# Four graph-attention layers: the sum over a tile's neighbours on VectorE in place of TensorE, in layers 0 to 2

### What does this kernel compute?

```python
h = maximum(layernorm(x), 0); x = x + gat(h, adj, W0, a0)        # layer 0: 4 heads, elu at the end
h = maximum(layernorm(x), 0); x = x + h@W1 + att(h, adj) @ h     # layer 1: 1 head
h = maximum(layernorm(x), 0); x = x + gat2(h, adj, weights, ...) # layer 2: 4 heads
h = maximum(layernorm(x), 0); x = x + qkv_attention(h, adj.T)    # layer 3: queries, keys, values
# gat: Wh = h @ W
#      e[i,j,h] = leaky_relu(s_i[i,h] + s_j[j,h]), -inf where adj[i,j] == 0
#      out[i]   = elu(sum over j of softmax_j(e)[i,j,h] * Wh[j,h,:])
```

### What does the change do?

In layers 0 to 2 VectorE weighs all positions of a tile in one pass, and then adds the upper half of the positions to the lower half, in place in the ring, until two are left, whose sum goes to an SBUF buffer and releases what waited for TensorE's sum. TensorE only transposes and projects in these layers. In layer 0 the scores of a tile are made in its own turn, as in layers 1 and 2. Layer 3 is as before.

```diff
     def total_y(self, L, n):
-        return self.bank(2 + n % 2, 0, D)
+        return self.half[:, n % 2, :] if L.n < 3 else self.bank(2 + n % 2, 0, D)
...
     def act_layer(self, e, L):
...
         for n in range(T):
-            if l > 1 or n == 0 or n >= AHEAD:
-                self.act_exp(e, L, n)
-            if l == 1 and n + 1 < AHEAD:
-                self.act_exp(e, L, n + 1)
+            if n and l == 1:
+                self.act_below(e, n - 1)
+            self.act_exp(e, L, n)
...
-            if n and l == 1:
-                self.act_below(e, n - 1)
...
+    def vec_sum(self, e, L, n):
+
+        vs, g, p = self.vs, self.rows(L, n)[:, :, 0:D], self.scores(L, n)[1]
+        c = KS[L.order[n]] + 1
         if L.n == 1:
             e.wait_ge(self.p_ok, T + n + 1)
         else:
             e.wait_ge(self.normal, self.normals(L, n))
+        v = g.rearrange("p k (h d) -> p k h d", h=L.heads)
+        e.tensor_tensor(v, v, wide(p, 3, L.hd), ALU.mult).then_inc(self.v)
+        while c > 2:
+            e.wait_ge(self.v, vs.up())
+            h = c // 2
+            e.tensor_tensor(g[:, 0:h, :], g[:, 0:h, :], g[:, c - h:c, :], ALU.add).then_inc(self.v)
+            c -= h
+        e.wait_ge(self.v, vs.up())
+        e.tensor_tensor(self.half[:, n % 2, :], g[:, 0, :], g[:, 1, :], ALU.add).then_inc(self.agg)
...
     def vec_layer(self, e, L):
...
         for n in range(T):
-            if L.n or n == 0 or n >= AHEAD:
-                self.vec_scores(e, L, n)
-            if L.n == 0 and (n == 0 or n >= AHEAD):
+            self.vec_scores(e, L, n)
+            if L.n == 0:
                 self.vec_places(e, n)
-            if L.n == 0 and n + 1 < AHEAD:
-                self.vec_scores(e, L, n + 1)
-                self.vec_places(e, n + 1)
             if L.n == 1:
                 self.vec_mutual(e, n)
-            if n and (L.n or n >= AHEAD):
+            if n:
                 self.vec_finish(e, L, n - 1)
                 self.vec_stats(e, l, n - 1)
             self.vec_normal(e, L, n)
-            self.vec_weigh(e, L, n)
-            if n and L.n == 0 and n < AHEAD:
-                self.vec_finish(e, L, n - 1)
-                self.vec_stats(e, l, n - 1)
+            self.vec_sum(e, L, n)
...
     def pe_layer(self, e, L):
...
         for n in range(T):
-            self.pe_sum(e, L, n)
-            if n and l == 1:
-                self.pe_hidden(e, l, n - 1)
-            if n and l < 4:
-                self.pe_project(e, l, n - 1)
-        if l < 4:
-            self.pe_hidden(e, l, T - 1)
-            self.pe_project(e, l, T - 1)
+            if l < 4:
+                self.pe_hidden(e, l, n)
+                self.pe_project(e, l, n)
+            else:
+                self.pe_sum(e, n)
```

More of the change, by code:

```diff
@@ L30 @@
 LAST = 14
-AHEAD = 28
 DIRECT = 7
@@ L564, in asked_for, with total_y @@
         return self.bank(4 if n % 2 == 0 else 6, 0, D)
-    def total_y(self, n):
-        return self.bank(2 + n % 2, 0, D)
+    def total_y(self, L, n):
+        return self.half[:, n % 2, :] if L.n < 3 else self.bank(2 + n % 2, 0, D)
     def landed(self, L, n):
@@ L947, in act_below @@
         e.wait_ge(self.agg, n + 1)
-        e.activation(em, self.total_y(n), ACT.Relu, scale=-1.0).then_inc(self.ex_in)
+        e.activation(em, self.total_y(LAYERS[0], n), ACT.Relu, scale=-1.0).then_inc(self.ex_in)
         e.wait_ge(self.ex_in, n + 1)
@@ L1388, in partial @@
         return self.half[:, n % 2, :]
-    def vec_weigh(self, e, L, n):
-        H, v0 = L.heads, D if L.n == 3 else 0
-        p, parts = self.scores(L, n)[1], self.pieces(L, n)
+    def vec_sum(self, e, L, n):
+        vs, g, p = self.vs, self.rows(L, n)[:, :, 0:D], self.scores(L, n)[1]
+        c = KS[L.order[n]] + 1
         if L.n == 1:
@@ L1397, in vec_weigh @@
             e.wait_ge(self.normal, self.normals(L, n))
+        v = g.rearrange("p k (h d) -> p k h d", h=L.heads)
[7 more added lines that the diff above has]
+        e.tensor_tensor(self.half[:, n % 2, :], g[:, 0, :], g[:, 1, :], ALU.add).then_inc(self.agg)
+    def vec_weigh(self, e, n):
+        L = LAYERS[3]
+        p, parts = self.scores(L, n)[1], self.pieces(L, n)
+        e.wait_ge(self.normal, self.normals(L, n))
         for a, b in parts:
-            g = self.rows(L, n)[:, a:b, v0:v0 + D].rearrange("p k (h d) -> p k h d", h=H)
+            g = self.rows(L, n)[:, a:b, D:2 * D].rearrange("p k (h d) -> p k h d", h=4)
             if (a, b) == parts[-1] and self.halved(L, n):
@@ L1402, in vec_weigh @@
                 e.wait_ge(self.v, self.vs.up())
-                e.tensor_reduce(self.partial(n), self.rows(L, n)[:, a:b, v0:v0 + D].rearrange("p k d -> p d k"), AX,
+                e.tensor_reduce(self.partial(n), self.rows(L, n)[:, a:b, D:2 * D].rearrange("p k d -> p d k"), AX,
                                 ALU.add).then_inc(self.weighed)
@@ L1410, in vec_finish @@
         vs, t = self.vs, L.order[n]
-        x, y = self.xs[:, t, :], self.total_y(n)
+        x, y = self.xs[:, t, :], self.total_y(L, n)
         e.wait_ge(self.agg, T * L.n + n + 1)
@@ L1473, in vec_last @@
                 self.vec_normal(e, L, n - 1)
-                self.vec_weigh(e, L, n - 1)
+                self.vec_weigh(e, n - 1)
             if n > 1:
@@ L1477, in vec_last @@
         self.vec_normal(e, L, T - 1)
-        self.vec_weigh(e, L, T - 1)
+        self.vec_weigh(e, T - 1)
         self.vec_finish(e, L, T - 2)
@@ L1583, in pe_project, with pe_sum @@
         x.then_inc(self.projected)
-    def pe_sum(self, e, L, n):
-        g, y, g0 = self.rows(L, n), self.total_y(n), T * L.n + n
-        v0, b = D if L.n == 3 else 0, KS[L.order[n]] + 1
+    def pe_sum(self, e, n):
+        L = LAYERS[3]
+        g, y, b = self.rows(L, n), self.total_y(L, n), KS[L.order[n]] + 1
         parts = self.pieces(L, n)
-        if g0 > 1:
-            e.wait_ge(self.x_new, g0 - 1)
+        e.wait_ge(self.x_new, 3 * T + n - 1)
         for i, (a, c) in enumerate(parts):
-            e.wait_ge(self.weighed, 2 * g0 + (i + 1) * (2 // len(parts)))
+            e.wait_ge(self.weighed, 2 * n + (i + 1) * (2 // len(parts)))
             whole = i == 1 and self.halved(L, n)
             for k in range(a, a + 1 if whole else c):
[L1596 to L1603, removed]
+                v = self.partial(n) if whole else g[:, k, D:2 * D]
+                e.matmul(y, self.ident[:], v, start=(k == SPARED), stop=False)
+        e.wait_ge(self.spared, n + 1)
+        for k in range(SPARED):
+            x = e.matmul(y, self.ident[:], g[:, k, D:2 * D], start=False, stop=(k == SPARED - 1))
         x.then_inc(self.agg)
```

### What does the profiler show before the change?

One profiled execution on the slowest core, in us unless ns is written; L12 is line 12 of the kernel. 1 busy time (PEld: TensorE's weight loads), 2 busy tenths in 40 slices (PEclk: granted clock), 3 DMA queues, 4 the chain that ended last, 5 costly groups with the idle time before them and its releaser, 6 DMA issues.

```text
span 1785.9 us, 15694 instructions
## 1 busy us (share of the span) xinstructions
PE 991.4 (56%) x4123; PEld 692.6 (39%) x4124; DVE 1115.1 (62%) x2523; ACT 635.6 (36%) x2069; POOL 1114.5 (62%) x1201
## 2 busy tenths in 40 slices
PE   2656500456677643766778147888885415345364
PEld 1444300334455422544555134555542314234243
DVE  1887661978767636965456288554441939668674
ACT  5787600123334420222233124334443314333343
POOL 1000067777777567777777777777745574777774
PEclk9655555677888765878899579889997756767677
DMA  9999679444555445544555555555546584777773
GB/s 350 384 384 382 214 239 221 122 126 127 135 134 140 111 123 117 140 133 135 138 143 148 136 128 165 151 156 165 167 139 208 159 234 152 225 238 231 235 230 99
DMA packets 171222, 328.81 MB, mean 184 GB/s; under 512 B 39918, under 2 KB 82935, under 8 KB 171128
## 3 DMA queue, kind: packets, MB, share of 16 engines
q0 software_dynamic: 65920, 197.88, 40.6%
q1 hardware_dynamic: 82600, 104.48, 17.6%
q10 hardware_dynamic: 22608, 25.40, 4.1%
HBM read 288.94 MB, written 38.72 MB: 183 GB/s over the span
## 4 chain that ended last, share of the span: by engine, by line
POOL 52%; issue 19%; PE 10%; ACT 7%; DVE 5%; DMA 4%; SPq 1%; ACTq 1%; POOLq 0%; DVEq 0%
POOL s_ring L750 49%; PE ps L1597 3%; ACT s_a L805 3%; DMA s_adj<-in_adj_dram 2%; PE ps L1540 2%; PE ps L1571 2%; POOL s_pay L737 2%; DMA s_ring<-s_tab,s_idx 1%; POOL out_dram L757 1%; DVE s_sc L1290 1%; DVE s_ring L1288 1%; PE ps L1576 1%; SPq L600 1%; DVE s_ring L1406 1%; ACT s_hb L853 1%
## 5 line engine op out<-in xcount | busy, mean ns | idle before, releaser
L750 POOL DMA_INDIRECT s_ring<-s_tab,s_idx x1104 | 1047.1, 948 | 419.0 <-issue 345.2
L1597 PE MATMUL ps<-s_ring,s_ident 128*128 128x256 f32 x1746 | 557.0, 482 | 530.3 <-DVE s_ring L1406 530.2
L1597 PEld LDWEIGHTS ps<-s_ring,s_ident 128*128 128x128 f32 x1746 | 416.1, 247 | 647.2 <-issue 498.2
L940 ACT ACTIVATE ps<-s_sc,s_least 128x9 f32<-128x9 f32 (+12 forms) x416 | 110.4, 266 | 503.2 <-DVE s_least L1276 265.8
L1406 DVE TENSOR_TENSOR s_ring<-s_ring,ps 128x1792 f32<-128x1792 f32 (+5 forms) x208 | 257.7, 1271 | 4.5
L1272 DVE SCALAR_TENSOR_TENSOR s_sc<-s_ring 128x36 f32<-128x36 f32 (+20 forms) x96 | 18.1, 188 | 256.7 <-DMA s_ring<-s_tab,s_idx 256.5
L737 POOL DMA_INDIRECT s_pay<-s_pay_t,s_rank_i x32 | 31.1, 973 | 221.6 <-DVE s_rank_f L1148 212.1
L1288 DVE TENSOR_TENSOR s_ring<-s_ring,ps 128x2304 f32<-128x2304 f32 (+12 forms) x32 | 87.0, 2720 | 114.7 <-DMA s_ring<-s_tab,s_idx 114.1
L805 ACT ACTIVATE s_a<-s_adj 128x4096 fp8e4<-128x4096 int32 x32 | 115.5, 3611 | 14.7 <-DMA s_adj<-in_adj_dram 14.7
L1403 DVE TENSOR_REDUCE s_half<-s_ring 128x256 f32<-128x768 f32 (+7 forms) x47 | 118.1, 2512 | 1.6
L905 ACT ACTIVATE s_hT<-ps 128x256 f32<-128x256 f32 x96 | 36.8, 383 | 212.7 <-PE ps L1551 211.7
(11 more groups left out here) (186 smaller groups left out, 1231.4 us busy)
## 6 DMA issues: line engine op xcount, KB each, us to landing
s_adj<-in_adj_dram SPq DMA_DIRECT2D x32, 2048.0 KB, 16.5
s_ring<-s_tab,s_idx POOLq DMA_INDIRECT x1104, 3.1
s_tab<-s_tb ACTq DMA_DIRECT2D x32, 256.0 KB, 2.6
s_ring<-s_tab SPq DMA_DIRECT2D x32, 256.0 KB, 3.3
s_ring<-s_pay SPq DMA_DIRECT2D x32, 132.0 KB, 2.3
s_tab<-s_tb ACTq DMA_DIRECT2D x32, 132.0 KB, 2.1
s_ring<-s_tab SPq DMA_DIRECT2D x32, 132.0 KB, 2.2
s_tab<-s_tb ACTq DMA_DIRECT2D x32, 129.0 KB, 2.3
```

The lines of the kernel that those rows point to most:

```text
L750: e.indirect_dma_start(g[:, k, 0:L.row], None, table, bass.IndirectOffsetOnAxis(ap=self.idx[:, t, k:k + 1], axis=0)).then_inc(self.gat[n % ...
L940: m = e.activation(p[:, :, h], s[:, :, h], ACT.Exp, bias=self.least[:, j, h:h + 1], scale=-1.0, accum_out=self.total[:, j, h:h + 1])
L1597: x = e.matmul(y, self.ident[:], v, start=(k == parts[0][0]), stop=((whole or k == b - 1) and L.n < 3))
```

### How long did it take before?

| what | value |
|---|---|
| time, median of 3 runs | 1785.69 us (1782.89 to 1794.46) |
| profiled execution, its own time | 1787.72 us |
| its span | 1785.9 us |
| PE busy | 991.4 us, 56% |
| DVE (VectorE) busy | 1115.1 us, 62% |
| ACT (ScalarE) busy | 635.6 us, 36% |
| POOL (GpSimd) busy | 1114.5 us, 62% |
| gathers, L750 | 1104, 948 ns each, 1047.1 us busy |
| matmuls of the sum, L1597 | 1746, 482 ns each, 557.0 us busy |
| share of POOL in the chain that ended last | 52%, 49% of it the gathers |

### Faster or slower?

New time over old: 1.0388, so slower.

The changed kernel takes 1853.92 us (median of 10 runs, 1851.1 to 1859.17) against 1785.04 us for the kernel before (median of 10 runs): the ratio is 1.0388, 95% interval 1.0367 to 1.0408. It is slower by about 69 us.

What follows compares the result with a forecast made beforehand. It took GpSimd's row gathers to bound layers 1 and 2, hiding VectorE's added work. Layer 0's end was to gain 13 us in the middle, less a little for a colder TensorE and later layer 2: 1774 us, range 1752 to 1796.

Steps and rivals of the forecast that it cites:

- VectorE is busy 178 of those 300 us, so more work for it there is mostly hidden.: Layers 1 and 2, 900 to 1200 us: GpSimd's gathers, 1.25 us each, set the pace, so VectorE's added work hardly costs time.
- Its last gather lands at 586 us and the gathers that need the whole new table go on only at 659.6.: End of layer 0: between these times five or six tiles are worked off one behind the other, an exception to gather-bound running.
- 0 to 22 us sooner, 13 in the middle.: Border of layers 0 and 1: gathering goes on this much sooner, 12.3 us after layer 0's last sum.
- The cycle of a tile in the drain of layer 0: End of layer 0: a tile of six positions takes about 8.4 us against 11, with adds on VectorE replacing TensorE's sum.
- 50 us net: VectorE's extra work over a layer: about 90 us of adds, less some 40 us of reductions and second passes.
- VectorE waits 2 us a tile: Strongest way to a slower kernel: look-ahead lost in layer 0, layer 2's drain longer, 1803 us; slower by over 1% 0.17.
- A colder TensorE ... take back a little.: Whole kernel: a colder TensorE and a slightly later end of layer 2 cost a little; no separate size given.

### Why was the prediction wrong?

**The main cause.** The kernel became slower because the new adds on VectorE read both inputs from SBUF, and GpSimd's gathers, which set the pace, stand still while such an add runs. The 1104 gathers grew from 1047 to 1118 us in sum, 71 us, for a loss of 69 us (1785 to 1854). With one input of every add moved to PSUM and as many elements added on VectorE, the gathers fell back to 1050 us and the kernel to 1793.6 us. Putting those partial sums back into SBUF, in one line, brought back 34.7 us. What else the change did nearly cancels out in the changed kernel: 16 us less idle time of GpSimd between layers 0 and 1, and 11 us more at the end of layer 2.

The Trainium skill, SBUF — State Buffer, section Who interferes with whom, says that a VectorE instruction with two SBUF inputs contends with a GpSimd instruction that reads SBUF, and that the order of issue decides which of the two blocks. The traces agree for the gathers: one that starts 60 ns or more into an add is held to its end, one that starts earlier is not. That an add is held by a gather they do not show: the adds of 128x768 elements take 957 to 960 ns, whether a gather was started before them or not. The same section reports a probe in which `tensor_tensor` did not stall DMAs, and infers that it can't stall the making of their descriptors; here gathers that GpSimd issues are stalled by it, by up to 3 us each, and the measurement decides. These gathers take their row numbers from a list in SBUF; that it is this read that is held fits, but no run separated it.

**The step that failed: "VectorE is busy 178 of those 300 us, so more work for it there is mostly hidden."** It took the pace of 1.25 us a gather as fixed whatever VectorE does, so the sum held no term for the gathers' own time, which rose by 71 us. Before the change the pace was all but fixed, under passes of VectorE up to 4.7 us long; but those multiply SBUF rows by weights in PSUM. The kind of the new work mattered, not its amount. A trace of the kernel before held the hint, in its chain of waits and its timeline, in an addition of two SBUF tensors that runs once a tile in layer 0:

```profile
641.07 0.44 DVE s_xs L1418
```

```profile
641.16 1.16 POOL L750 DMA_INDIRECT s_ring<-s_tab,s_idx  x1 [0.30 <-issue]
```

The gather that starts within it takes 1.16 us, not 0.95, and ends 0.81 us after it. In the whole trace six gathers start inside such an addition, and all six are held. At 0.44 us a tile the hold costs almost nothing. In the changed kernel there are 275 us of such adds.

**"Its last gather lands at 586 us and the gathers that need the whole new table go on only at 659.6."** The first half was misread. The chain of waits leaves GpSimd at 582 because it turns to another engine there, not because the gathers end. GpSimd's own timeline of the kernel before shows it:

```profile
609.25 0.95 POOL L750 DMA_INDIRECT s_ring<-s_tab,s_idx  x1 [0.31 <-issue]
622.41 0.94 POOL L750 DMA_INDIRECT s_ring<-s_tab,s_idx  x1 [12.21 <-issue]
...
659.60 0.94 POOL L750 DMA_INDIRECT s_ring<-s_tab,s_idx  x1 [7.28 <-DMA s_tab<-s_tb]
```

The last gather of layer 0 ends at 610.2, and the idle time to be won at this border was a pause of 12.2 us and, beyond the usual gap of 0.3, one of 7.0, 19 in all.

**"0 to 22 us sooner, 13 in the middle."** (The middle of 0 to 22 is 11.) The forecast was that layer 0's last sum ends at 625 to 647 us instead of 647.3. It ended at 652.3, as its gathers had been held:

```profile
651.86 0.42 DVE L1402 TENSOR_TENSOR s_half<-s_ring 128x256 f32<-128x256 f32 x1
```

With the partial sums in PSUM it ended at 636.2, the middle of the forecast:

```profile
635.76 0.42 DVE L1397 TENSOR_TENSOR s_half<-s_ring,ps 128x256 f32<-128x256 f32 x1
```

So this term was about right, for a kernel whose gathers are not held. GpSimd's idle time at the border tells the same: with the sums in PSUM it fell from 19.2 to 7.1 us, 12 less. In the changed kernel it fell to 3.3 us, 15.9 less, but there the last gather of layer 0 ended 24 us later, at 634.4, and that hid part of the drain. The cycle of a tile in the drain of layer 0 was to be 8.4 us in place of 11; measured, weighing passes of six positions follow each other by 7.5 us, those of seven by 7.83. The chain of waits of the kernel after shows the latter:

```profile
589.47 2.03 DVE s_ring L1395
...
597.30 2.03 DVE s_ring L1395
```

**"50 us net" of VectorE's work a layer.** Measured 54 (1277.0 less 1115.1 us, by three). The way to a slower kernel, "VectorE waits 2 us a tile" in layer 0, did not happen: VectorE was never idle in front of the instruction that takes up ScalarE's sums of exponentials there. The drain of layer 2, named beside it, did lengthen, by 11 us; the next step tells why.

**"A colder TensorE ... take back a little."** Right in kind, mis-sized: the sum left about 1 us for it (1785.7 less 13 is 1772.7, and the forecast was 1774). From 310 to 1200 us TensorE, without its sums, ran at a granted clock of 0.50 to 0.56, where it had 0.76 to 0.83; in the last 117 us of layer 2's gathers it had 0.69, and before the change 0.97 in the last 121. The way from the last gather of layer 2 to layer 3's full table grew from 53.3 to 64.7 us, by 11. With useless matmuls added in layer 2 the granted clock on that way rose to 0.98, it took 37.6 us, and the changed kernel fell by 27 us to 1827.0. The Trainium skill, TensorE: Matmul & The Clock Gate, section What's actually happening, says that the default is the throttled state and that activity releases it; the traces agree, in that added matmuls alone raised the clock.

With both costs taken away, partial sums in PSUM and the added matmuls, the kernel took 1766.7 us, 0.9885 of the kernel before (0.986 to 0.9909). So a gain of the forecast kind was there, 12 us at the border of layers 0 and 1. The rest of that kernel's gain, 15 us on the way from layer 2 to layer 3 (38.6 us instead of 53.3), came with the added matmuls and was not forecast. With the partial sums in PSUM but without those matmuls the way takes 66.0 us, which eats the 12 us up: 1793.6 us, no faster than before.

### What carries over to other kernels?

Before work is moved onto an engine that "has room", look at where its operands lie, not only at its busy share: on VectorE an addition of two SBUF tensors, above all a long one, stopped gathers that GpSimd issues, by up to 3 us each, and the same addition with one input in PSUM did not. When a stage is paced by one engine, compare the mean duration of that engine's instructions beside each kind of work on the others; one long record (1.16 us among 0.95) is enough to suspect it. And to know when an engine ran out of work, read its own timeline: a chain of waits only shows the engine that it follows.

### What did the runs show of the hardware?

The hold is exact: 108 of 109 gathers held in the changed kernel end 805 to 830 ns after the add's end, whatever the add's length, while an undisturbed gather takes 946 ns. Against the kernel with the partial sums in PSUM, adds of at most 1.28 us (302 us in all) cost the gathers 38 us in sum, and adds of up to 3.36 us (275 in all) cost them 68. So splitting helped here, and moving one operand to PSUM ended it.

The length of the way into layer 3 went with TensorE's granted clock: with 12 useless matmuls a tile in layer 2 it is some 38 us long at a granted clock of 0.97 or 0.98, without them 65 to 66 us at 0.68. In the kernel before it is 53.3 us at 0.85; whether such matmuls would shorten it there too is not shown, since its tiles have TensorE's sums on that way as well.
